# Mixture-of-experts results weighted on eviction and added in DRAM, with token lists made by matmuls

### What does this kernel compute?

```python
x = x + _L0_attn_ref(_layernorm(x), ...)
x = x + _L0_xattn_ref(8, 256, 512, ..., _layernorm(x), ctx_2048)
x = x + _L0_ffn_ref(_layernorm(x), ...)

def _L0_ffn_ref(hidden_states, gate_w, expert_bias, w_gate, w_up, w_down, sw_gate, sw_up, sw_down):
    TOP_K = 4
    ...
    scores = jax.nn.sigmoid(x @ gate_w.T)                      # 2048 tokens, 16 experts
    _, topk_idx = lax.top_k(scores + expert_bias[None, :], TOP_K)
    topk_w = jnp.take_along_axis(scores, topk_idx, axis=-1)
    topk_w = topk_w / jnp.sum(topk_w, axis=-1, keepdims=True)
    combine = zeros((T, E)).at[arange(T)[:, None], topk_idx].set(topk_w)
    def step(acc, ws):
        wg, wu, wd, cw = ws
        return (acc + cw[:, None] * (silu(x @ wg.T) * (x @ wu.T) @ wd.T), None)
    routed, _ = lax.scan(step, zeros_like(x), (w_gate, w_up, w_down, combine.T))
    shared = silu(x @ sw_gate.T) * (x @ sw_up.T) @ sw_down.T
    return routed + shared
```

### Which lines change?

The token list, and now a list of weights, are made in SBUF before the first shared unit: for each choice VectorE makes a one-hot row of its place's column and one of its place's row, the latter times token number and times weight, and 64 float32 matmuls sum their products into one PSUM bank. The list in DRAM, its 64 scatters, its loading and its turning go. ScalarE scales a result by its token's weight as it leaves PSUM. `acc` is stored to the output after the shared units, and each unit's results are added to the output by indirect transfers that accumulate; as two units may hold the same token, a unit's first store waits until the store of the unit before has landed. The rows per choice in DRAM, their collection and the final sums go. Unused places add to 256 spare rows behind the output.

```diff
@@ sync
-                sp.wait_ge(scattered, 16 * NT * TOPK)
-                sp.dma_start(list_i[:, :], listed.rearrange("(r p) o -> r (p o)", p=P)).then_inc(list_loaded, 16)
+                for t in range(NT):
+                    sp.wait_ge(added, t + 1)
+                    sp.dma_start(out_rows[t], acc[:, t, :]).then_inc(out_stored, 16)
                 for par in range(2):
                     sp.wait_ge(y_stored[par], 16 * UR * len(range(SU + par, UN, 2)))
-                def collect(i, n): ...
-                def store(t): ...
...
@@ gpsimd
-                pool.wait_ge(rt, PLACED)
-                for t in range(NT):
-                    for k in range(TOPK):
-                        pool.indirect_dma_start(listed, bass.IndirectOffsetOnAxis(placei[:, k, t:t + 1], 0),
-                                                ids[:, t, k:k + 1], None).then_inc(scattered, 16)
                 def slot(g):
                     if (g + 3).exists:
                         fetch(g + 3)
                     pool.wait_ge(y_at_set, g.u + 1).then_inc(pool_passed, 1)
+                    if g.first(SU + 1):
+                        pool.wait_ge(out_stored, 16 * NT)
+                    else:
+                        pool.wait_ge(y_stored[1 - g.par], 16 * UR * (g.turn + g.par)).then_inc(pool_passed, 1)
                     for h in range(UR):
                         pool.wait_ge(y_made, UR * g.u + (h + 1)).then_inc(pool_passed, 1)
-                        pool.indirect_dma_start(yr, bass.IndirectOffsetOnAxis(y_at[:, g.par, h:h + 1], 0),
-                                                y[:, g.par, h, :], None).then_inc(y_stored[g.par], 16)
+                        pool.indirect_dma_start(out, bass.IndirectOffsetOnAxis(y_at[:, g.par, h:h + 1], 0),
+                                                y[:, g.par, h, :], None, compute_op=ALU.add)\
+                            .then_inc(y_stored[g.par], 16)
@@ scalar
-                        act.activation(y[:, g.par, h, :], dps[:, h, :], ACT.Copy).then_inc(y_made, 1)
+                        act.activation(y[:, g.par, h, :], dps[:, h, :], ACT.Copy,
+                                       scale=list_f[:, 2, bass.ds(UR * g.u + h, 1)]).then_inc(y_made, 1)
@@ vector
+                def hots(q):
+                    par, k, t = q % 2, q * HT // NT, slice(q * HT % NT, q * HT % NT + HT)
+                    if q > 1:
+                        dve.wait_ge(list_up, q - 1)
...
+                    ids, ws = hot_row[:, par, :, 0, :], hot_row[:, par, :, 1, :]
+                    dve.tensor_tensor(ws, each(row_start[:, k, t], LR), across(row_starts, LR), ALU.is_equal)\
+                       .then_inc(hot_made, 1)
+                    dve.tensor_tensor(hot[:, par, :, :], each(column[:, k, t], P), across(columns, P), ALU.is_equal)\
+                       .then_inc(hot_made, 1)
+                    dve.wait_ge(hot_made, 4 * q + 1)
+                    dve.tensor_tensor(ids, ws, each(token_no[:, t], LR), ALU.mult).then_inc(hot_made, 1)
+                    dve.wait_ge(hot_made, 4 * q + 3)
+                    dve.tensor_tensor(ws, ws, each(wk[:, k, t], LR), ALU.mult).then_inc(hot_made, 1)
+                def lists():
+                    tokens, rows, ws = (list_f[:, n, :] for n in range(3))
+                    number = xps[:, 0, 0:LR]
+                    dve.wait_ge(list_up, HOTS)
...
                 places()
+                for q in range(HOTS):
+                    hots(q)
+                lists()
+                set_at(Unit(0, SU))
+                set_at(Unit(0, SU + 1))
+                set_y_at(Unit(0, SU))
                 x_rest(Unit(0, 0))
...
                 slots(dve, slot)
-                dve.wait_ge(added, UR * SU)
-                for n in range(YW):
-                    total(0, n, first=True)
-                with dve.Fori(1, NT // YW) as i:
-                    for n in range(YW):
-                        total(i, n)
@@ tensor
                 pe.wait_ge(rt, 4)
+                for q in range(HOTS):
+                    pe.wait_ge(hot_made, 4 * q + 4)
+                    for t in range(HT):
+                        last = pe.matmul(xps[:, 0, 0:2 * LR], hot[:, q % 2, t, :],
+                                         hot_row[:, q % 2, t, :, :],
+                                         start=(q == 0 and t == 0), stop=(q == HOTS - 1 and t == HT - 1))
+                    last.then_inc(list_up, 1)
+                pe.wait_ge(list_made, 4)
                 turn(Unit(0, 0))
```

More of the change, by code:

```diff
@@ L1458, in _, with moe_phase @@
                 logits(B - 1)
-def moe_phase(nc, a, acc, ident, cw, mask, xn, listed, yr, out):
+def moe_phase(nc, a, acc, ident, cw, mask, xn, out):
     W1 = 2 * KC * I
@@ L1473, in moe_phase @@
     UN = SU + RU
-    YW = 4
-    PLACED = 19
+    HT = NT // 2
+    HOTS = TOPK * NT // HT
     with ExitStack() as ctx:
@@ L1494, in moe_phase @@
         y = sb("y_rows", [P, 2, UR, D])
[L1495 to L1499, removed]
+        hot = sb("place_hot", [P, 2, HT, P])
+        hot_row = sb("row_hot", [P, 2, HT, 2, LR])
+        parts = [P, NE * NT, SU, RU, 1, P, LR, LR, NT]
+        consts = sb("routing_consts", [P, sum(parts)])
+        at = np.cumsum([0] + parts)
+        before, same, starts, unit_no, expert_row, columns, row_starts, unused, token_no = (
+            consts[:, at[n]:at[n + 1]] for n in range(len(parts)))
         ones = sb("ones", [P, P])
-        ids = sb("choice_ids", [P, NT, TOPK], I32)
-        unused = sb("unused_places", [LR, P], I32)
         tot = sb("tile_counts", [P, NE, NT])
@@ L1514, in moe_phase @@
         placei = sb("places_int", [P, TOPK, NT], I32)
+        column_i = sb("place_columns_int", [P, TOPK, NT], I32)
+        column = sb("place_columns", [P, TOPK, NT])
+        row_start = sb("place_row_starts", [P, TOPK, NT])
         wk = sb("place_weights", [P, TOPK, NT])
@@ L1518, in moe_phase @@
         w_rows = sb("weight_rows", [P, RU])
[L1519 to L1522, removed]
+        list_i = sb("list_int", [P, LR], I32)
+        token_i = sb("list_tokens_int", [P, LR], I32)
+        list_f = sb("list", [P, 3, LR])
         w_at = sb("w_at", [P, 2, 1], I32)
@@ L1531, in moe_phase @@
         const_loaded = sem("const_loaded")
-        ids_loaded = sem("ids_loaded")
         const_set = sem("const_set")
         pool_passed = sem("pool_passed")
-        emptied = sem("list_emptied")
-        unused_loaded = sem("unused_loaded")
         ranks_up = sem("ranks_up")
         rt = sem("routing_step")
-        scattered = sem("scattered")
-        list_loaded = sem("list_loaded")
+        hot_made = sem("hot_made")
         list_made = sem("list_made")
@@ L1566, in moe_phase @@
         y_stored = [sem("y_stored_even"), sem("y_stored_odd")]
-        y_got = [sem(f"y_got_{r}") for r in range(YW)]
-        summed = sem("summed")
         out_stored = sem("out_stored")
@@ L1585, in __init__ @@
                 self.split = 2 * i + (c - (SU - 2) if self.routed else c)
-                self.lists = self.known and c == SU - 2
             def __add__(self, k):
@@ L1607, in slots @@
                 slot(Unit(0, c))
-        yd = yr[0:TOPK * B * S, :].rearrange("(k t p) d -> t p k d", k=TOPK, p=P)
         xd = xn.rearrange("(u h p) d -> u p h d", p=P, h=UR)
-        out_rows = out.rearrange("(t p) d -> t p d", p=P)
+        out_rows = out[0:B * S, :].rearrange("(t p) d -> t p d", p=P)
         w1_rows = a["moe_w1"].rearrange("e p c -> (e p) c")
@@ L1623, in _ @@
                 sp.dma_start(consts[:, :], a["routing"]).then_inc(const_loaded, 16)
-                sp.dma_start(unused[:, :], a["unused_places"]).then_inc(unused_loaded, 16)
                 x_shared(0)
@@ L1627, in _ @@
                 sp.dma_start(raw1[:, 0, :], a["moe_w1"][0]).then_inc(s1_got[0], 16)
-                sp.dma_start(ids[:, :, :], a["choice_ids"]).then_inc(ids_loaded, 16)
                 sp.dma_start(raw2[:, 0, :], a["moe_w2"][0]).then_inc(s2_got[0], 16)
@@ L1633, in _ @@
                     x_shared(g)
-                sp.wait_ge(scattered, 16 * NT * TOPK)
-                sp.dma_start(list_i[:, :], listed.rearrange("(r p) o -> r (p o)", p=P)).then_inc(list_loaded, 16)
+                for t in range(NT):
+                    sp.wait_ge(added, t + 1)
+                    sp.dma_start(out_rows[t], acc[:, t, :]).then_inc(out_stored, 16)
                 for par in range(2):
                     sp.wait_ge(y_stored[par], 16 * UR * len(range(SU + par, UN, 2)))
[L1640 to L1649, removed]
-                for n in range(YW):
-                    collect(0, n)
-                with sp.Fori(1, NT // YW) as i:
-                    for n in range(YW):
[L1655 to L1659, removed]
             @block.gpsimd
@@ L1753, in slot @@
                         w2_first(g + 1)
-                    if (g + 2).exists and not g.lists:
+                    if (g + 2).exists:
                         x_first(g + 2)
@@ L1760, in slot @@
```

(71 more changed lines are left out.)

4 lines of the change are left out of this document (removed).

### What did one profiled run look like?

One profiled execution on the slowest core, in us unless ns is written; L12 is line 12 of the kernel. 1 busy time (PEld: TensorE's weight loads), 2 busy tenths in 40 slices (PEclk: granted clock), 3 DMA queues, 4 the chain that ended last, 5 costly groups with the idle time before them and its releaser, 6 DMA issues. The chain is left out here.

```text
span 1653.5 us, 23064 instructions
## 1 busy us (share of the span) xinstructions
PE 1402.8 (85%) x8114; PEld 1216.3 (74%) x8114; DVE 973.9 (59%) x1432; ACT 638.0 (39%) x990; POOL 733.4 (44%) x589
## 2 busy tenths in 40 slices
PE   5999999999947999999999235958999999999930
PEld 4888888888845887878887234848999899988930
DVE  5333434333325666988989876426666666665657
ACT  4222112212115544555454113215666656655610
POOL 2133213321224444434452105745777777777710
PEclk9899999999968999999999556978999999999975
DMA  5000000000012332333331105717777777777768
GB/s 207 13 14 13 0 13 13 13 0 0 0 34 81 110 109 95 102 116 115 115 127 64 38 26 144 44 38 248 265 271 277 262 264 260 278 257 247 275 246 305
DMA packets 64184, 210.80 MB, mean 127 GB/s; under 512 B 10038, under 2 KB 10610, under 8 KB 57220
## 3 DMA queue, kind: packets, MB, share of 16 engines
q0 software_dynamic: 30656, 123.31, 21.6%
q1 hardware_dynamic: 33476, 86.80, 16.7%
HBM read 176.97 MB, written 33.11 MB: 127 GB/s over the span
## 5 line engine op out<-in xcount | busy, mean ns | idle before, releaser
L1984 PE MATMUL m_g_ps<-m_xT_halves_sb,m_w_halves_sb 128*128 128x256 f32 x2640 | 334.9, 287 | 1.3 <-DVE m_w_halves_sb L1780 0.9
L1984 PEld LDWEIGHTS m_g_ps<-m_xT_halves_sb,m_w_halves_sb 128*128 128x128 f32 x2640 | 325.3, 195 | 2.2 <-issue 2.0
L526 PE MATMUL proj_ps<-attn_w_halves_sb,hT_halves_sb 128*128 128x512 f32 x768 | 206.0, 430 | 1.4 <-DVE hT_halves_sb L368 1.4
L526 PEld LDWEIGHTS proj_ps<-attn_w_halves_sb,hT_halves_sb 128*128 128x128 f32 x768 | 156.6, 207 | 43.5 <-ACT gate_rows_sb L279 2.3
L1364 PE MATMUL k_g_ps<-cols_halves,k_w_halves_sb 128*128 128x512 f32 x768 | 184.0, 396 | 4.5 <-DVE k_hidden_halves_sb L1251 3.1
L1376 PE MATMUL k_d_ps<-k_w_halves_sb,k_hidden_halves_sb 128*128 128x512 f32 x768 | 185.6, 395 | 0.0
L1364 PEld LDWEIGHTS k_g_ps<-cols_halves,k_w_halves_sb 128*128 128x128 f32 x768 | 145.2, 191 | 35.9 <-issue 4.1
L1376 PEld LDWEIGHTS k_d_ps<-k_w_halves_sb,k_hidden_halves_sb 128*128 128x128 f32 x768 | 142.9, 189 | 31.5 <-issue 2.9
L2000 PE MATMUL m_d_ps<-m_w_halves_sb,m_hidden_halves_sb 128*128 128x512 f32 x660 | 162.6, 396 | 0.0
L1780 DVE TENSOR_TENSOR m_w_halves_sb<-m_w_raw_sb,m_w_halves_sb 128x2048 fp32r<-128x2048 f32 x49 | 112.4, 2293 | 77.8 <-ACT m_w_halves_sb L1713 77.8
L217 POOL TENSOR_TENSOR qk_rows_sb<-rot_cos_sb,rot_sin_sb 128x512 f32<-128x512 f32 x32 | 40.8, 1275 | 256.0 <-DVE rot_sin_sb L382 256.0
(11 more groups left out here) (210 smaller groups left out, 2238.3 us busy)
## 6 DMA issues: line engine op xcount, KB each, us to landing
k_w_raw_sb<-ffn_w SPq DMA_DIRECT2D x64, 512.0 KB, 3.4
m_y_of_tile_sb<-expert_rows SPq DMA_DIRECT2D x16, 1024.0 KB, 7.6
xin_sb<-x SPq DMA_DIRECT2D x8, 512.0 KB, 3.3
k_x_sb<-x SPq DMA_DIRECT2D x8, 512.0 KB, 4.2
k_vT_sb<-ctx SPq DMA_DIRECT2D x8, 512.0 KB, 3.5
xn_rows<-k_xn_rows_of_batch_sb SPq DMA_DIRECT2D x8, 512.0 KB, 3.0
m_x_rows_sb<-xn_rows SPq DMA_DIRECT2D x8, 512.0 KB, 9.6
out<-acc SPq DMA_DIRECT2D x16, 256.0 KB, 7.2
```

Source lines behind the costliest of these rows:

```text
L526: last = pe.matmul(pps[:, w, :], hT[:, i, st, k, :], whl[:, j, w, k, :], start=(n == 0 and k == 0), stop=(n == 2 and k == KC - 1))
L1984: last = pe.matmul(gps[:, g.par, part, c, :], w1h[:, g.par, i, w:w + P], xh[:, g.par, j, k, :], start=(m == 0 and k == 0), stop=(m == 2 an ...
```

### What were the times without the change?

| | us |
|---|---|
| median of 3 executions | 1641.49 (1636.83 to 1647.52) |
| profiled execution, its own time | 1655.28 |
| its span in the trace | 1653.5 |
| TensorE busy | 1402.8 (85%) |
| VectorE busy | 973.9 (59%) |
| GpSimd busy | 733.4 (44%) |
| ScalarE busy | 638.0 (39%) |

### What did the forecast say?

TensorE was taken to bound the expert phase. From 1641 us, 10 more for the lists, 60 less for the tail and 10 more for the routed stage gave about 1600 us, range 1572 to 1680.

### Faster or slower?

Slower: a run takes 1.1% more time than it did.

The changed kernel takes 1659.94 us (median of 4, 1659.16 to 1665.76) against 1644.51 us for the kernel before (median of 4, 1636.83 to 1648.97). The ratio is 1.0106, 95% interval 1.0058 to 1.0155: slower by about 15 us, clear of the noise but only 1%. The profiled execution has a span of 1657.4 us.

What follows compares the result with a forecast made beforehand.

Steps and rivals of the forecast that it cites:

- the tail: After the last store of the routed stage: collecting and summing go, less some 4 us for the last addition, 60 us saved.
- The step that failed: Routed stage: waiting for the store before and adding, which reads the output, were allowed 0.2 us a unit, 10 us.
- premise that TensorE bounds the expert phase: Expert phase: TensorE runs 8 shared and 47 routed units in succession, with one hole between and a tail behind.
- The rival that it named: Routed stage: adding stores landing in 10.2 us make a unit 12.2 instead of 9.55 us, ending near 1715 us; slower 0.26.
- The lists: Ahead of the first shared unit: making them costs up to 45 us, the closed hole returns about 31, net 10 us later.
- eight rounds of one-hot rows: List making on VectorE: four operations a round, about 4 us each, so 32 us, about 40 with small steps and waiting.
- the hole behind the shared units: TensorE's gap between shared and routed units, for scatters and list loading: about 31 us, closed by making the lists earlier.
- the matmuls of the lists: List making on TensorE: 64 float32 matmuls of 188 columns beside VectorE's rounds, eight needing at most 5 us.

### Why was the prediction wrong?

**The main cause.** Adding the results in DRAM made each routed unit 1.42 us longer, 10.97 instead of 9.55 us from one unit's stores to the next, and over 46.5 units that is 66 us, more than the 59 us that the tail gave back. With plain stores and all the rest of the change in place the unit was 9.53 us and the kernel took 1601 us, 2.8% less than the kernel before. By the unit lengths GpSimd, which issues the gathers and stores, is the first limit in the changed kernel: an adding store of 128 rows takes it 1.59 us to issue, a plain one 0.99, and with six issues a unit its stream fills 10.75 of 10.97 us. Adding takes GpSimd about 1.75 us a unit more than plain stores: 1.2 us are the two longer issues, and the rest, going by issues that are not held, are longer waits for VectorE (last section). Plain stores with an idle fill of 1.03 us ahead of each on GpSimd, some 2.0 us a unit and so a little more than adding takes, gave 10.96 us a unit with the DMA engines at 69%: time on GpSimd is enough by itself.

**A second limit just below.** Adding also raises the DMA engines' work from 7.4 to 9.3 us a unit for the same rows. It does not set the changed kernel's pace alone: with only half of each row added the DMA share fell to 0.74 and the unit stayed at 10.94. But what adding does to the transfers stands right behind, 0.2 us below: with one issue a unit moved from GpSimd to SyncE and the row gathers issued earlier the unit was still 10.76 us, and only when half the bytes were left out as well did it fall to 9.54. With either limit left in place nearly the whole loss remains, so undoing one shows next to nothing. That difference of 0.2 us rests on one execution of each kernel.

**The step that failed.** The prediction allowed 0.2 us a unit, 10 us, for what adding costs in the routed stage; it measured 1.42 us and 66 us. The total lies inside the stated range, but a gain of some 40 us was forecast and a loss of 15 came. Its premise that TensorE bounds the expert phase held before (292.58 of 300 us busy in the routed stage) and not after (264.77). It read "GpSimd has little slack" from its waits for results, but left the sum undone: before the change GpSimd was busy 231.69 of 300 us, 7.4 us a unit, and with six gaps of 0.3 us that makes 9.2 of 9.55 us. There was room for about 0.35 us a unit, and the change added 0.6 us to each of two issues. The DMA engines' 1.9 us a unit more, the second limit, had no term of its own either. The longer issue could not be read from the kernel before, which has no adding store; that anything more than a sixth of a microsecond a store would show, could.

**The rival that it named** was right in direction and wrong in mechanism. It had the new wait for the landing of the store before cost 2.7 us a unit, if an adding store lands in twice 5.1 us. Landing took 6.1 us, and GpSimd's stores were kept waiting for a landing once, 4.5 us, at the last unit. With plain stores under the same wait the unit was 9.53 us, so the wait itself cost nothing.

**The terms that held.** The lists were put at 10 us net: the first routed unit starts 8 us later, counted from the last matmul of the routing counts; eight rounds of one-hot rows took about 4 us each on VectorE (0.93, 1.22, 0.93 and 0.94 us), as estimated, and the hole behind the shared units closed. For the matmuls of the lists it read a row of two records (1.06 us) as two matmuls; the kernel issues one there, and a float32 matmul leaves two records, as the 64 of the lists leave 128. Its bound of 5 us for eight held all the same: 4.0 us in the first two rounds and 2.81 in the others. The tail was put at 60 us: from the last store's issue to the end it went from 67.1 to 8.5 us, 58.6 less. Scaling each result by its weight as it leaves PSUM lengthened ScalarE's copy from 588 to 677 ns and cost nothing that the runs show, as the 9.53 us with plain stores include it.

**Open.** The run with GpSimd relieved and whole rows added does not tell whether the DMA engines' throughput or the stores' longer landing (7.0 us there, 4.7 with half rows) holds it; its waits show both, since the tile of store indices holds only two units. With plain stores a load of 576 KB more a unit, which nobody reads, gave 10.06 us at a DMA share of 0.87, so load as such explains part. No run takes away GpSimd's waits for VectorE (last section), so what they cost the unit is not shown.

### What carries over to other kernels?

Before work is moved into transfers, add up the stream of the engine that issues them, busy time and gaps, per unit, and set it against the unit: here it was 9.2 of 9.55 us, and 1.2 us more of issue decided the outcome. A tail saved once (59 us) is used up by 1.3 us a turn in a loop of 47. And where undoing one suspect changes nothing, undo several together before they are acquitted: from 10.97 us, moving an issue to SyncE, gathering rows earlier or adding half of each row left the unit at 10.94, 10.75 and 10.94 us, the first two together at 10.76, and all three together at 9.54.

### What did the runs show of the hardware that was not expected?

GpSimd's issues are often held by VectorE. A gather or store whose issue starts while VectorE subtracts two SBUF tiles (the weight halves) ends a fixed time behind that subtraction, whatever its start: in the kernel after, from 1200 to 1500 us, 0.81 to 0.82 us behind it for a weight gather (9 cases), 0.85 to 0.87 for a row gather (18), 1.46 to 1.57 for an adding store (27). None there that starts inside such a subtraction escapes, and the subtractions keep their 2.29 and 1.23 us (2.31 at most), with an issue already running or not. (With plain stores a few issues that start within 0.04 us of a subtraction's start are not held.) One held and one free issue, from the timelines of VectorE and GpSimd:

```profile
1308.71 1.28 DVE L1758 TENSOR_TENSOR m_xT_halves_sb<-m_x_ps,m_xT_halves_sb 128x512 fp32r<-128x512 f32 x2
1313.84 2.29 DVE L1746 TENSOR_TENSOR m_w_halves_sb<-m_w_raw_sb,m_w_halves_sb 128x2048 fp32r<-128x2048 f32 x1 [3.85 <-ACT m_w_halves_sb L1679]
...
1308.79 1.58 POOL L1663 DMA_INDIRECT out<-m_y_rows_sb,m_y_at_sb  x1 [0.30 <-issue]
...
1314.53 2.42 POOL L1635 DMA_INDIRECT m_w_raw_sb<-moe_w,m_w_at_sb  x1 [0.30 <-issue]
```

The subtraction ends at 1316.13 and the gather at 1316.95, 0.82 us later, though it began at 1314.53 and its like takes 0.94. The store at 1308.79 began inside a subtraction that has one input in PSUM and took its usual 1.58 us.

The Trainium skill, page "SBUF — State Buffer", section "Who interferes with whom", says that a VectorE instruction with both inputs in SBUF contends with a GpSimd instruction that reads SBUF, and that the port pair they share is an exclusive lock. By that rule the held gather and the store that was not held come out as the trace has them, if an issue counts as a GpSimd instruction that reads SBUF. The same section infers that such a two-input instruction does not hold up the writing of a transfer's descriptors, its orders to the DMA engines; here the issue of a transfer is held, 2.42 us instead of 0.94, and the measurement decides. Its rule that the order of issue decides who blocks is seen only one way round: no subtraction waited for an issue that had begun before it.

So part of GpSimd's 8.95 us a unit is waiting for VectorE; an issue of 0.94 us that is caught costs up to 2.67. As an estimate, six issues that are not held take 2 x 1.58 + 1.02 + 0.98 + 2 x 0.94 = 7.04 us by the timeline of the kernel after, so the waiting is about 1.9 us a unit.
